# A new order of the steps on all five engine queues of an attention kernel

**Profile.** One profiled execution on the slowest core, in us unless ns is written; L12 is line 12 of the kernel. 1 busy time (PEld: TensorE's weight loads), 2 busy tenths in 40 slices (PEclk: granted clock), 3 DMA queues, 4 the chain that ended last, 5 costly groups with the idle time before them and its releaser, 6 DMA issues. The chain is left out here.

```text
span 1673.9 us, 38272 instructions
## 1 busy us (share of the span) xinstructions
PE 1588.6 (95%) x14048; PEld 1105.9 (66%) x14048; DVE 1448.8 (87%) x2773; ACT 1372.5 (82%) x3186; POOL 936.8 (56%) x731
## 2 busy tenths in 40 slices
PE   4799889999999999999999999999999999999996
PEld 3565556676667766676677676677666777667664
DVE  4599889789888997899978899889998899887986
ACT  4588878769988798878988789887997879896794
POOL 6325524437745477534865359553694547856383
PEclk9899999999999999999999999999999999999998
DMA  9999885467884879748885579857788487885422
GB/s 213 224 240 220 210 223 179 110 175 181 249 245 129 186 190 271 225 117 186 228 266 174 153 177 239 268 165 162 188 253 258 131 186 193 263 263 141 106 89 101
DMA packets 357434, 325.52 MB, mean 194 GB/s; under 512 B 145792, under 2 KB 248192, under 8 KB 357248
## 3 DMA queue, kind: packets, MB, share of 16 engines
q1 hardware_dynamic: 353472, 322.55, 72.6%
q10 hardware_dynamic: 3776, 0.54, 0.3%
HBM read 245.38 MB, written 83.89 MB: 197 GB/s over the span
## 5 line engine op out<-in xcount | busy, mean ns | idle before, releaser
L1881 PE MATMUL bank<-ring_hi,w_sb 128*128 128x512 f32 x2368 | 787.8, 398 | 16.3 <-issue 12.1
L1666 ACT ACTIVATE probs<-probs,shift 128x512 f32<-128x512 f32 x1024 | 730.3, 719 | 44.8 <-DVE shift L1768 44.2
L1768 DVE CUSTOM_DVE_ANT_0 probs<-bank,mask_l 128x512 f32<-128x512 f32 x1024 | 654.6, 678 | 96.5 <-PE bank L1942 81.2
L1551 POOL TENSOR_TENSOR w_sb<-w_raw,w_sb 128x512 fp32r<-128x512 f32 x320 | 413.5, 1299 | 447.2 <-ACT w_sb L1623 446.9
L1784 DVE STREAM_TRANSPOSE turned_p<-probs 128x2048 f32<-128x2048 f32 x256 | 588.3, 2302 | 60.8 <-ACT probs L1666 44.2
L1881 PEld LDWEIGHTS bank<-ring_hi,w_sb 128*128 128x128 f32 x2368 | 444.0, 189 | 138.9 <-issue 38.3
L1881 PE MATMUL bank<-ring_lo,w_sb 128*128 128x512 f32 x1184 | 467.9, 395 | 0.0
L1942 PE MATMUL bank<-k_stack,q_stack 96*128 96x512 f32 x1024 | 354.7, 416 | 18.2 <-DMA q_stack<-q_hi_d 7.1
L1962 PE MATMUL bank<-turned_p,v_all 32*32 32x512 f32 x8192 | 292.7, 604 | 13.0 <-issue 7.0
L1942 PEld LDWEIGHTS bank<-k_stack,q_stack 96*128 96x128 f32 x1024 | 189.6, 191 | 141.4 <-issue 61.3
L1881 PEld LDWEIGHTS bank<-ring_lo,w_sb 128*128 128x128 f32 x1184 | 224.3, 189 | 50.6 <-issue 5.9
(11 more groups left out here) (75 smaller groups left out, 967.2 us busy)
## 6 DMA issues: line engine op xcount, KB each, us to landing
w_raw<-w_d SPq DMA_DIRECT2D x144, 256.0 KB, 3.9
q_stack<-q_hi_d SPq DMA_DIRECT2D x128, 256.0 KB, 4.3
w_raw<-in_L_xattn_Wo_dram SPq DMA_DIRECT2D x128, 256.0 KB, 3.3
q_hi_d<-part_hi SPq DMA_DIRECT2D x64, 256.0 KB, 3.5
q_lo_d<-part SPq DMA_DIRECT2D x64, 256.0 KB, 3.8
q_stack<-q_lo_d SPq DMA_DIRECT2D x64, 256.0 KB, 4.2
v_all<-v_d SPq DMA_DIRECT2D x256, 64.0 KB, 2.8
out_dram<-y_sb SPq DMA_DIRECT2D x32, 512.0 KB, 4.7
```

Source lines behind the costliest of these rows:

```text
L1551: nc.gpsimd.tensor_tensor(w_sb[:, n % NW, 1, :, :], w_raw[:, n % NW, 1, :, :], w_sb[:, n % NW, 0, :, :].bitcast(F32), ALU.subtract).then_i ...
L1666: nc.scalar.activation(probs[:, st % 2, h, :], probs[:, st % 2, h, :], ACT.Exp, scale=-1.0, bias=shift[:, g % 2, i:i + 1], accum_out=sums[ ...
L1768: nc.vector.tensor_tensor_reduce(out=probs[:, st % 2, h, :], in0=S_ps[h][:, :], in1=mask_l[:, lb, :], scale=-1.0, scalar=HIGHEST, op0=ALU. ...
L1881: mm = nc.tensor.matmul(C[c][:, :], w_sb[:, n_w, (1, 0, 0)[third], d % 4, :], (hi, lo, hi)[third], start=(n == 0), stop=(n == 23))
```

**Old kernel.**

| | before |
|---|---|
| measured, median of 3 | 1674.28 us |
| span of the profiled execution | 1673.9 us |
| PE busy | 1588.6 us (95%), 14048 matmuls |
| PE weight loads busy | 1105.9 us (66%) |
| DVE busy | 1448.8 us (87%) |
| ACT busy | 1372.5 us (82%) |
| POOL busy | 936.8 us (56%) |
| transfers | 325.52 MB, mean 194 GB/s |

**Task.**

```python
q = hidden_state @ Wq + bq
k = encoder_hidden_state @ Wk + bk
v = encoder_hidden_state @ Wv + bv
q = q.reshape(b, l, KVH, GROUPS, HD).transpose(0, 2, 3, 1, 4)
k = k.reshape(b, s, KVH, HD).transpose(0, 2, 1, 3)
v = v.reshape(b, s, KVH, HD).transpose(0, 2, 1, 3)
scale = 1.0 / jnp.sqrt(jnp.asarray(HD, q.dtype))
scores = jnp.einsum('bkgld,bksd->bkgls', q, k) * scale
scores = scores + encoder_attention_mask[:, :, None, :, :]
attn = jax.nn.softmax(scores, axis=-1)
out = jnp.einsum('bkgls,bksd->bkgld', attn, v)
out = out.transpose(0, 3, 1, 2, 4).reshape(b, l, H)
out = out @ Wo + bo
x = out + hidden_state
mu = jnp.mean(x, axis=-1, keepdims=True)
var = jnp.var(x, axis=-1, keepdims=True)
return (x - mu) * jax.lax.rsqrt(var + EPS) * gamma + beta
```

**Change tried.** Nearly every number in PLACES is another one: the steps of all five engines stand in a new order. The instructions, their operands, their waits, the order of the tiles and the buffers are the same. Numbers of different engines can't be compared, only those of one engine. The diff is cut to the head (the stretch ahead of batch 0, and the first steps of batch 0) and one line of the last batch; the rest of it is more of the same kind.

```diff
@@ -21,911 +21,911 @@
 BASE = {1: 232.33, 2: 435.46, 3: 639.46, 4: 840.58, 5: 1043.23, 6: 1245.48, 7: 1448.77}
 PLACES = {
     "pro": {
-        "x_load C": (-1.753, 5.540),
...
-        "x_hi C": (10.567, 11.126, 17.583, 18.638, 19.099, 19.939, 20.968, 22.078),
-        "x_lo C": (13.190, 13.627, 15.646, 18.300, 19.947, 21.525, 22.520, 22.612),
-        "x_load X": (17.044, 22.077),
...
+        "x_load C": (-1.753, 0.800146),
...
+        "x_hi C": (13.3504674, 14.6182077, 15.8863995, 17.1552522, 20.9664294, 23.5126117, 24.7885517, 27.3435317),
+        "x_lo C": (11.9478588, 14.9679513, 17.9842726, 24.0057364, 29.9978355, 32.9725176, 35.9335496, 38.8796847),
+        "x_load X": (10.9744683, 13.493494),
...
         "w_load kv": (
-            (8.000, 13.800),
-            (12.580, 12.569),
-            (39.527, 42.159),
-            (25.585, 26.448),
+            (8., 13.8),
+            (5.8987555, 3.3494508),
+            (33.1447336, 35.4999295),
+            (18.5056996, 28.343069),
         ),
         "w_hi kv": (
-            (0.254, 9.476),
-            (26.820, 27.674),
-            (46.657, 48.048),
-            (38.949, 39.940),
+            (18.4249593, 19.6956943),
+            (22.2395205, 26.0660417),
+            (51.6636081, 54.1589763),
...
         "w_lo kv": (
-            (-0.011, 13.186),
...
-        ),
...
-        "lo kv": (25.570, 38.412),
-        "store kv": (38.107, 38.107),
+            (20.9950045, 27.0017859),
+            (41.8098131, 44.7229676),
+            (67.4283682, 70.1681898),
+            (56.2305467, 61.8693727),
+        ),
...
+        "lo kv": (50.5136879, 59.0499597),
+        "store kv": (23.4596968, 37.8303316),
...
         "w_load Q": (
-            (23.287, 24.722),
+            (8.4366119, 15.9995968),
         ),
...
         "w_lo Q": (
-            (34.630, 38.930),
...
-        "lo Q": (46.865,),
-        "store Q": (45.459,),
-        "v_turn": (None, None, 50.574, 46.451),
-        "v_store": (None, None, 66.051, 49.181),
+            (47.6183278, 53.3721173),
...
+        "lo Q": (64.6488704,),
+        "store Q": (40.1351734,),
+        "v_turn": (None, None, 59.3334769, 57.7599075),
+        "v_store": (None, None, 55.5966318, 53.4546432),
     },
...
     "first": {
         "score": (
...
-            (64.263, 64.490, 64.729, 65.125, 65.239, 65.501, 65.569, 66.631, 70.230, 70.993, 71.033, 71.571, 72.414, 73.675, 74.206, 78.236),
...
+            (57.6705986, 58.2268912, 59.3459837, 61.0557753, 61.6369383, 62.8102807, 64.0066557, 64.617195, 65.2341553, 65.8575646, 71.7338683, 72.4128398, 75.157353, 77.2351409, 77.9283205, 79.3125101),
...
-        "stack": (52.701, 77.364, 82.777, 111.918, 118.414, 153.577, 168.308, 197.908),
...
+        "stack": (46.9175659, 71.6357411, 82.6173896, 99.6440882, 127.6272919, 137.6530738, 157.7939185, 176.1384989),
...
         "mm q": (
             None,
-            (53.880, 54.342, 54.816, 55.582, 55.750, 56.061, 56.652, 57.927, 60.395, 60.775, 60.845, 61.414),
...
+            (56.5672319, 57.1189153, 58.7864375, 59.9129078, 60.4843415, 62.2236095, 63.4084682, 66.4874013, 67.1235932, 67.7660176, 68.4145013, 69.0688213),
...
         "w_load q": (
             None,
-            (42.845, 46.949),
...
+            (44.6656845, 49.1151102),
...
-        "z_store o": (177.515, 187.740, 197.414, 210.689),
+        "z_store o": (1602.200082, 2242.4977213, 2846.4218244, 2972.1264611),
...
```

More of the change, by code:

```diff
@@ L119 @@
+            (94.8503908, 99.259389, 105.820399, 109.7942721),
+            (114.5793645, 121.1655147, 125.4431069, 129.8320849),
+            (135.2202628, 140.6995694, 149.0521696, 151.8785305),
+            (158.5926345, 167.5035473, 172.5796712, 176.6732975),
+            (186.8591488, 190.8434108, 198.5494922, 204.9867474),
+            (210.3091684, 217.2713787, 221.6321528, 226.9389843),
+            (232.357277, 235.1078944, 240.6757646, 244.4165352),
         ),
         "pv_out": (
-            (88.499, 88.976, 92.985, 94.480),
@@ L198 @@
             None,
-            (49.173, 53.107),
-            (57.894, 64.469),
-            (70.346, 72.139),
-            (79.020, 86.938),
-            (106.881, 109.065),
-            (115.595, 117.656),
-            (125.756, 132.246),
+            (55.3904403, 57.8340409),
+            (65.98245, 67.0872552),
+            (82.5346113, 84.1898538),
+            (88.8311745, 97.9465985),
+            (105.3188229, 106.6519005),
+            (113.3040125, 115.968777),
+            (124.8475179, 128.4350053),
         ),
@@ L208 @@
             None,
[L209 to L216 removed]
[4 rows of a table removed]
+            (72.8888099, 75.5907677),
+            (78.2746892, 83.6078582),
+            (88.874714, 94.0816901),
+            (96.6587066, 99.2242381),
+            (104.3339973, 109.4043114),
+            (111.922705, 116.9452286),
+            (129.3948455, 131.8657072),
+        ),
[4 rows of a table added]
@@ L238 @@
+            (190.8386045, 201.3250785),
+            (207.4282425, 215.7383414),
+            (222.2478378, 225.714244),
         ),
         "w_lo Q": (
-            (179.350, 184.439),
-            (193.032, 195.551),
-            (210.521, 211.432),
-            (224.028, 227.497),
-        ),
-        "keep Q": (200.399, 218.385, 221.207, 237.841),
-        "hi Q": (200.978, 218.385, 224.816, 242.087),
-        "lo Q": (210.532, 225.976, 238.368, 250.031),
-        "store Q": (203.660, 223.960, 237.553, 246.077),
@@ L252 @@
+        "lo Q": (209.2619699, 226.7399574, 237.0441929, 242.289727),
+        "store Q": (187.9063582, 208.9197027, 221.9050898, 235.4729972),
+        "v_turn": (None, None, 184.8399137, 216.4029631),
+        "v_store": (None, None, 174.4706205, 189.6119331),
+        "relay": (75.36705, 80.8251722, 104.5830629, 109.5046222, 119.3538924, 144.3718127, 154.4438721, 167.8049863, 182.8389806, 207.1171036, 231.5426252, 323.3961886),
     },
@@ L293 @@
+            (38.8274678, 45.0578903, 49.4878488, 54.8211412),
+            (61.1173171, 67.5301615, 73.1100206, 78.7412423),
+            (84.4024927, 91.0469683, 92.0014537, 99.6981056),
+            (112.3994626, 115.3211787, 122.0212638, 129.3727007),
+            (138.0451606, 143.0401591, 147.9702207, 160.409569),
+            (167.3408526, 177.5410508, 183.5502365, 188.8341776),
+            (197.7562553, 204.7568707, 208.3193176, 214.330317),
         ),
         "pv_out": (
-            (31.447, 34.117, 34.221, 36.304),
@@ new lines @@
+            (161.6362027, 162.4215965, 167.8979551, 173.2890641),
+            (188.2896236, 188.93408, 192.0642773, 193.2702266),
+            (219.2082, 219.8117714, 224.0628304, 224.7486138),
+        ),
+        "stack": (-30.5647736, -8.5156038, 17.2383974, 42.5295938, 55.7889776, 76.5630078, 126.6819949, 139.8260489),
+        "recip": (37.929938, 52.1496358, 85.3487887, 104.5668438, 128.470853, 163.8384375, 196.6168225, 219.0158315),
+        "spread": (34.2478524, 59.1877176, 89.0821521, 111.9289329, 137.2542881, 179.2563068, 196.3973283, 211.7925798),
@@ L354 @@
+            (135.048265, 139.4238287),
+            (145.8569288, 147.971001),
+            (152.1796445, 158.4367984),
+        ),
[4 rows of a table added]
         "mm q": (
@@ L368 @@
             None,
-            (-12.720, -8.962),
-            (1.660, 6.447),
-            (8.915, 11.397),
-            (22.308, 23.408),
+            (-32.3237814, -27.0041884),
+            (-17.9083112, -6.5948333),
+            (1.1778112, 5.1292902),
+            (7.1258056, 9.1324124),
         ),
@@ L378 @@
             None,
-            (-4.047, -0.812),
-            (9.385, 15.906),
-            (24.598, 25.914),
-            (34.876, 35.337),
+            (-0.5990017, 4.6491444),
+            (9.9274321, 17.3033486),
+            (22.6895623, 31.3312848),
+            (36.583378, 38.550464),
         ),
@@ L426 @@
+            (183.4948405, 192.0611984),
+            (198.5813767, 200.7721839),
+            (202.9689353, 209.5825638),
+        ),
[4 rows of a table added]
         "mm o": (
[8 rows of a table removed]
[8 rows of a table added]
         ),
         "w_load o": (
-            (29.395, 38.529),
-            (42.597, 51.115),
-            (64.322, 64.322),
-            (68.739, 72.865),
-            (68.750, 76.069),
-            (75.602, 84.389),
-            (104.357, 104.346),
-            (106.695, 115.261),
+            (21.3602232, 27.597243),
+            (29.7030266, 44.7124833),
+            (46.9075729, 51.3227311),
+            (53.5558543, 64.8973541),
+            (62.609816, 71.859214),
+            (69.5290481, 78.9513967),
+            (86.1745502, 83.7571679),
+            (88.6203694, 96.0261055),
@@ L468 @@
-        "v_store": (None, None, 163.069, 186.478),
-        "y_turn o": (69.720, 75.246, 96.247, 99.055, 102.662, 121.951, 125.199, 147.959),
-        "y_add o": (70.871, 77.255, 95.665, 100.324, 102.737, 127.625, 129.101, 148.277),
```

(133 more changed lines are left out.)

514 lines of the change are left out of this document (210 added, 304 removed), and 544 rows, old and new, of the table PLACES.

**Estimate beforehand.** TensorE was taken to bound the kernel, busy 196.66 of 200 us in a steady batch, so only idle time could be won. 1674.3 + 0.5 (start) - 4 (first score) - 1 (steady batches) gave about 1670 us, range 1656 to 1686.

**After the run.** New time over old: 1.0159, so slower.

| | before | with the new order |
|---|---|---|
| measured, median | 1674.54 us (1672.96 to 1676.73, 4 runs) | 1703.08 us (1700.71 to 1704.21, 4 runs) |
| span of the profiled execution | 1673.9 us | 1698.2 us |

The ratio is 1.0159, with a 95% interval of 1.0138 to 1.0180. The kernel became 28.5 us slower (1703.08 - 1674.54), where 1670 was predicted with 1686 as the top of the range.

What follows compares the result with a forecast made beforehand.

Steps and rivals of the forecast that it cites:

- TensorE as the bound, and the start: Whole kernel and its start: TensorE bounds it; first matmul at 18.2 instead of 17.1 us, 0 to 1 us lost.
- The first score 4 us sooner: Batch 0: stack of queries and keys issued ahead of the store of v, first score some 4 us sooner than 61.43.
- The steady batches: Steady batches: no step seen moved far against its neighbours; put at 1 us of gain in sum.
- The other side: Six steady batches: a later transpose holds up the 128-matmul block, 1.7 us more each, 1680 us; chance of slower 0.35.

**Why the prediction was wrong.**

**The main cause.** The kernel went from 1674.54 to 1703.08 us because in the five steady batches, 2 to 6, TensorE waits more for the same work: it was idle for 31.8 us there instead of 13.0. The profiled executions are 24.3 us apart, and these batches took 22.9 us longer; within them the stretch between the first and the third probability-times-v block of each batch took 22.1 (247.1 to 269.2 us over the five). In that stretch TensorE's gaps at four steps rose from 1.4 to 20.5 us: 8.3 at a transpose of output tile 1, 5.0 ahead of output tile 0, 4.8 ahead of the second probability-times-v block, 2.4 at the scores of group 3. Each ends at a load that the new order of the sync queue brings late: a residual for which VectorE stands still (13.7 us over the five batches, 0 before; besides its late issue it took 7.0 us to land as a mean instead of 4.0, with six other loads issued right behind it), attention chunks for which ScalarE does (11.4 us, 0.3 before), a v load (issued at 901.11 instead of 875.34 us in batch 4, 26 us later, while the batch itself was 10 us behind) and a stack load (914.01 instead of 887.73). As ScalarE and VectorE work in order, a wait for a load that isn't urgent holds up the urgent step behind it. The busy times of the five batches agree within 4.1 us on every engine. Those 4.1 us are TensorE's: its clock, 1.00 as a mean in both kernels, was at half speed for 6.8 us with the new order and never before.

**How far this is shown.** That these loads together make these gaps is shown, in the new order: moving the residual, the stack and the v load sooner took the transpose's gap from 8.3 to 0.0 us and the scores' from 2.4 to 0.0 (a longer gap ahead of them gave the loads more time as well). That repairing them wins the time back is not so. With those three moved the kernel took 1725.39 us, as output tile 0 then had 33.4 us of gaps; with the copy of output tile 1 sooner and the high parts of two chunks later as well, 1704.24; with all that was named put right, and the four gaps down to 1.7 us, 1711.92, as 20.6 us came up at the sums behind the probability-times-v block. The time didn't vanish, it moved to the next load: TensorE's idle time in the five batches was 47.4, 31.3 and 35.8 us in these three, against 31.8. A part of it also became slower matmuls. In the first of the three the clock was at half speed for 37.5 us, in batch 4 from just ahead of the end of a gap of 6.74 us, and TensorE was busy 6.4 us longer for the same work. And the same late places put into the kernel before cost nearly nothing: 1675.01, 1676.22 and 1678.02 us, against 1674.54. So no single place is at fault, nor this handful; it is how they meet the rest of the order.

What the trace shows beside this is how much else the transfer engines carry. Between the second and the third probability-times-v block, where 18.6 of the 22.9 us were lost, they move 6.8 MB per batch with the new order and 3.5 before, at a busy share of 0.86 instead of 0.41: two further stacks, four context loads of the next batch and a query store now lie there. With the late loads put into the kernel before it is 4.6 MB at 0.57 to 0.59, which fits their costing nothing. In the new order itself the attention chunks' loads landed no more slowly than before (3.8 and 3.9 us as a mean of 20), so their lateness is one of issue. In the three kernels with a v load, a stack and a residual moved ahead of them or beside them (1725.39, 1704.24 and 1711.92 us) they took 5.5, 5.5 and 6.0 us: there a load moved ahead did push back another. That the bytes in this part of the batch are what separates the two orders wasn't isolated: no run took the second of these stacks or the context loads out of it, so whether that would restore the old time stays open. The Trainium skill, Perfetto Trace Analysis, section What "DMA-bound" means, names the DMA engines and the issuing sequencer as separate limits. The traces show the first nearly reached in single windows, with shares of 1.01 to 1.06 at 275 to 326 GB/s, and of the second that a v load of four transfers holds the sync queue for 1.8 us (1.77 before, 1.76 and 1.78 in two of the runs).

**TensorE as the bound, and the start.** TensorE bounds the kernel in both orders, and no engine's busy time changed by more than 3.2 us over the whole span. The first matmul was put at 18.2 us (17.1 before), from four operations of GpSimd of 1.25 us each behind 13.2 us, the fourth the first low weight part, and came at 18.04. This held.

**The first score 4 us sooner.** This failed: it came 2.4 us later, at 63.83 instead of 61.43. The step looked only at what stands ahead of the stack's load on the sync queue. That load waits for the store of the first query tile, and the tile itself had become longer, 12.1 us instead of 7.1, which the prediction never priced: TensorE waits 1.87 and 0.54 us within it for low parts of its input chunks, and is busy for 9.67 us instead of 7.09 at a mean clock of 0.67 instead of 0.77. The tile was done at 48.4 instead of 43.0, the store went out at 52.66 instead of 47.70, the stack's load at 56.77 instead of 54.45. Little of this lasts, since the kernel is 2.5 us behind by the first such block of batch 2; instead of the 4 us of gain there were 2.5 of loss.

**The steady batches.** "In the steady batches I see no step moved far against its neighbours; I put them at 1 us in sum" is the step that decided the outcome: they lost 22.9 us. The order of the sync queue did tell a part of it: the fourth residual had gone behind the second half of an output weight whose buffer is freed only by output tile 0, one v load behind half an output weight too, and one stack behind the last attention chunk. What failed is the 1 us for these batches: it took the waits for loads to be as before, and no load was followed to the step that uses it.

**The other side.** It was named in the right place, the steady batches, with 1.7 us in each of six and 1680 us in all. It was 4.6 us in each of five (22.9 / 5), and not by a transpose that holds up the block of 128 matmuls: TensorE's waits name no transpose of VectorE's, and the one transpose with a gap is TensorE's own, behind VectorE's late addition of a residual. So mechanism and size were both off, and the range, which ended at 1686, was too narrow for a change that touches nearly every step.

**What to carry to other kernels.**

When an order is changed, go through the loads first: for each, what does it stand behind on the issuing queue (is that waiting for a buffer?), and which in-order engine will stand still at its first use, with what urgent step behind it; the wait then shows at another step than the one that caused it. Compare the bytes between two fixed steps of a batch, not the mean share: 0.75 and 0.74 over the five batches hid 0.41 and 0.86 between the second and the third probability-times-v block. And don't count on mending such an order one step at a time: six repairs moved the gap, none took the time down, and where one long gap replaced several short ones the clock fell too.

**What the runs showed that wasn't expected.**

- A load's landing time depends on the crowd. One attention chunk of 128x512 numbers, issued at 915.97 us in a window with a share of 1.06, landed and was used 8.4 us later, at 924.36, with the engine that uses it idle for the last 5.41 us.
- A share near 1 has no one rate: 1.04 at 308 GB/s, 1.06 at 275 and 283 GB/s, 1.01 at 326 GB/s, with a mean of 194 GB/s in the kernel before. (It reads over 1 because a packet's whole time counts in the window in which it starts.)
- Long gaps cost twice. In the kernel with a gap of 6.74 us at output tile 0 of batch 4, the granted clock fell to half 1.9 us ahead of the gap's end and stayed there for 5.0 us behind it. Over the five batches it was at half for 37.5 us, and TensorE was busy for 6.4 us more with the same work. In the new order it fell behind a gap of 2.40 us as well.
- Late loads can be free. Five late places in the kernel before cost between 0 and 4 us, while 20.5 us of gaps stand behind comparable places in the new order. The transfers around them differ, 4.6 against 6.8 MB between the second and the third block; that this is the reason wasn't tested.
- Kernels with the same first two batches were up to 6.3 us apart by the start of the third (480.1 and 486.4 us), so in a kernel of this kind one profile's marks across stretches with different history aren't to be compared; intervals within the changed stretch are.
